# Attention among a tile's rows: scores in row strips, transposed once more with the maximum subtracted, one exponent per eight heads, values stationary in column strips

## The diff under test

The class is rewritten, and with it the order of the work in the three stages.

- Queries and keys are kept twice, once with the odd and once with the even heads' features at zero (`queries_by_parity`, `keys_by_parity`), so that a strip of 32 features gives one head at a time. Queries are scaled by 0.25. In each strip one feature row of the other parity is 1 in the keys (`marker`).
- The scores of a step are 8 matmuls over 32 feature rows (four strips, two parities). VectorE takes the negative maximum per row and head and writes it into a tile that is zero but for those columns; TensorE turns it (`tensor_max`), and VectorE adds it to the queries (`vector_queries`). Where the keys have a 1, the second score product then subtracts the maximum.
- That second product, `scoresT`, has keys and queries exchanged, so it comes out transposed, as the heads' product wants it, and ScalarE takes one exponent over all eight heads (`scalar_exp`).
- The heads' product has values as stationary operand in strips of 32 columns, and the same product with ones gives the sums; the result is feature by row (`tensor_out`), and VectorE divides (`vector_out`).
- A step's score block holds the scores of step n and the transposed scores of step n-1, in two halves, so that two strips of one double bank's bank don't run at once; between the halves TensorE waits for its own first half. In the relative stage the heads' product of step n-2 stands between the halves.
- Only the first group's queries and keys are projected ahead of the steps; those of the other groups are made in steps of the loop (`prepare`), at least two steps ahead of their use.
- The divided heads come out feature by row, as the output projection wants them, so that its input's transposes go (relative and expert stage); in the latent stage two transposes turn them back (`rows`).

The core of the diff; the removed methods stand in the listing above:

```diff
+    def vector_tables(self):
+        k, dve, n = self.k, self.k.nc.vector, self.n
+        for tile in self.top:
+            dve.memset(tile[:], 0.0).then_inc(self.cleared.tick(), 1)
+        for tile in self.values:
+            dve.memset(tile[:], 0.0).then_inc(self.cleared.tick(), 1)
+        dve.memset(self.ones[:], 0.0).then_inc(self.cleared.tick(), 1)
...
+        dve.tensor_reduce(self.parity[:], self.head_mask[:].rearrange("p (a e) -> p e a", e=2), AX.X, ALU.add
+                          ).then_inc(self.tables_set.tick(), 1)
...
+    def scores_of(self, slot, n):
+
+        return slot[0:n].rearrange("p b (a x) -> p (b a) x", a=2)[:, :, 0:2 * n]
+
+    def tensor_scores(self, step, cols, wait_inputs, between=None):
+
+        pe, two = self.k.nc.tensor, self.two
+        parts = []
+        if self.halves(step):
+            n, c = self.width_of(step // 2), step % 2
+            slot = two.claim(pe, ("scores", step))
+            wait_inputs(step // 2)
+            parts.append((slot, n, 0, lambda rows, e, c=c, cs=cols(step // 2): (self.q[rows, c, e, cs],
+                                                                               self.keys[rows, c, e, cs])))
+        if self.halves(step - 1):
+            n, c = self.width_of((step - 1) // 2), (step - 1) % 2
+            slot = two.claim(pe, ("scoresT", step - 1))
+            pe.wait_ge(*self.one.emptied(("max", step - 1)))
+            parts.append((slot, n, 1, lambda rows, e, c=c, n=n, cs=cols((step - 1) // 2): (
+                self.keys[rows, c, e, cs], self.q_max[(step - 1) % 2][rows, e, 0:n])))
...
+        for first in range(2):
             if self.mask is not None:
...
+                for slot, n, turned, _ in parts:
+                    fixed, moving = (self.hidden, self.idents) if turned else (self.idents, self.hidden)
+                    for b in range(2):
+                        pe.matmul(self.scores_of(slot.t, n)[:, 2 * b + (first ^ turned), :], fixed[0:n, 0, 0:n],
+                                  moving[0:n, 0:2, 0:n], start=True, stop=False)
+            if first:
+                if between is not None:
+                    between()
+                pe.wait_ge(*self.strips_done.now())
+            for e in range(2):
+                for b in range(2):
+                    for slot, n, turned, operands in parts:
+                        j = 2 * b + (first ^ turned)
+                        fixed, moving = operands(slice(j * self.STRIP, (j + 1) * self.STRIP), e)
+                        last[turned] = pe.matmul(self.scores_of(slot.t, n)[:, j, e * n:(e + 1) * n], fixed, moving,
+                                                 start=self.mask is None, stop=self.mask is None or e == 1)
+            if not first:
+                last[parts[-1][2]].then_inc(self.strips_done.tick(), 1)
+        for slot, _, turned, _ in parts:
+            last[turned].then_inc(slot.full, 1)
+
+    def tensor_max(self, step):
+        pe, n = self.k.nc.tensor, self.width_of(step // 2)
+        bank = self.one.claim(pe, ("max", step))
+        pe.wait_ge(*self.two.emptied(("scores", step)))
+        for e in range(2):
+            ins = pe.transpose(bank.t[:, e * n:(e + 1) * n], self.top[step % 2][0:n, e * P:(e + 1) * P],
+                               self.k.ident[0:n, 0:n])
         ins.then_inc(bank.full, 1)
...
+        for col, weight in ((0, lambda j, e: v[0:n, self.JS * c + j, e * self.STRIP:(e + 1) * self.STRIP]),
+                            (P, lambda j, e: self.ones[0:n, e, :])):
+            for e in range(2):
+                for j in range(self.JS):
+                    ins = pe.matmul(bank.t[j * self.STRIP:(j + 1) * self.STRIP, col:col + n], weight(j, e),
+                                    self.pT[step % 3][0:n, 2 * j + e, 0:n], start=(e == 0), stop=(e == 1))
...
     def scalar_exp(self, step):
...
+        act.activation(self.pT[step % 3][0:n, :, 0:n].rearrange("p (j e) t -> p j e t", e=2),
+                       self.scores_of(self.two.tile(("scoresT", step)), n).rearrange("p j (e t) -> p j e t", e=2),
+                       ACT.Exp).then_inc(self.two.free(("scoresT", step)), 1)
...
+    def vector_queries(self, step, cols):
+
+        dve, n, key = self.k.nc.vector, self.width_of(step // 2), ("max", step)
         dve.wait_ge(*self.one.full(key))
+        if step >= 2:
+            dve.wait_ge(*self.two.full(("scoresT", step - 2)))
+        dve.tensor_tensor(self.q_max[step % 2][:, :, 0:n],
+                          self.one.tile(key)[:, 0:2 * n].rearrange("p (e t) -> p e t", e=2),
+                          self.q[:, step % 2, :, cols(step // 2)], ALU.add).then_inc(self.one.free(key), 1)
+
+    def vector_out(self, step, dst):
...
+        dve.reciprocal(inverse[:, 0:n], self.one.tile(key)[:, P:P + n]).then_inc(self.inverse_done.tick(), 1)
+        dve.wait_ge(*self.inverse_done.at(step + 1))
+        dve.tensor_tensor(dst, self.one.tile(key)[:, 0:n], inverse[:, 0:n], ALU.mult).then_inc(self.one.free(key), 1)
```

The order in the latent stage, TensorE and VectorE (ScalarE's has the exponent of step n-1, the values and the projections' copies):

```diff
+            for name, m in PROJ:
+                project(name, 0, m)
+            for n in range(2 * B + 3):
+                att.tensor_scores(n, cols, wait_inputs)
+                if att.halves(n - 2):
+                    att.tensor_out(n - 2)
+                if att.halves(n) and n % 2 == 0:
+                    values(n // 2)
+                if att.halves(n):
+                    att.tensor_max(n)
+                if last_of(n) >= 0:
+                    rows(last_of(n))
+                prepare(n, project)
+                if last_of(n) >= 0:
+                    k.nxt.tensor(last_of(n), one)
...
+            for n in range(2 * B + 3):
+                if att.halves(n):
+                    att.vector_max(n)
...
+                    att.vector_queries(n, cols)
+                if att.halves(n - 2):
...
+                    att.vector_out(n - 2, heads[b % 2][:, half, :])
+                prepare(n, project)
+                if last_of(n) >= 0:
+                    b = last_of(n)
+                    dve.wait_ge(*one.full(("rows", b)))
+                    dve.tensor_tensor(k.x[0:T, b, :], k.x[0:T, b, :], one.tile(("rows", b))[0:T, 0:D],
+                                      ALU.add).then_inc(one.free(("rows", b)), 1)
+                    dve.wait_ge(*one.emptied(("rows", b)))
                     k.nxt.vector(b)
```

More of the change, by code:

```diff
@@ L1058, in __init__ @@
         self.head_mask, self.head_mask_loaded = s.plain("head_features")
[L1059 to L1062, removed]
+        self.q, self.keys = (s.sb(f"{name}_by_parity", [P, DC, 2, B * T]) for name in ("queries", "keys"))
@@ L1088, in tensor_scores @@
             if self.mask is not None:
[L1089 removed]
+                if step == 0:
                     pe.wait_ge(*self.mask_set.at(2))
[L1091 to L1103 removed]
@@ L1167, in vector_out @@
[L1167 to L1177 removed]
+        if step == 0:
+            dve.wait_ge(*self.cleared.at(2))
@@ new lines, in tensor @@
+            for name, m in PROJ:
+                project(name, 0, m)
+            for n in range(2 * B + 4):
+                if att.halves(n) or att.halves(n - 1):
+                    att.tensor_scores(n, cols, wait_inputs, lambda: heads(n))
+                else:
+                    heads(n)
+                if at(n, 0) >= 0:
+                    values(at(n, 0))
+                if att.halves(n):
+                    att.tensor_max(n)
+                if at(n, 4) >= 0:
+                    out(at(n, 4))
+                prepare(n, project)
+                if at(n, 5) >= 0:
+                    k.nxt.tensor(at(n, 5), one)
@@ L2786, in tensor @@
-            for i in range(TILES):
-                pe.wait_ge(*one.emptied(("oT", i)))
+                for c in range(DC):
+                    pe.wait_ge(*one.emptied(("lnT", g, c)))
+            for name, m in PROJ:
+                project(name, 0, m)
+            for n in range(2 * TILES + 2):
+                att.tensor_scores(n, cols, wait_inputs)
+                if att.halves(n - 2):
+                    att.tensor_out(n - 2)
+                if att.halves(n) and n % 2 == 0:
+                    values(n // 2)
+                if att.halves(n):
+                    att.tensor_max(n)
+                prepare(n, project)
@@ L2788, in tensor @@
+            for step in range(2 * TILES):
+                pe.wait_ge(*one.emptied(("out", step)))
             pe.wait_ge(*wp_loaded.at(1))
```

684 lines of the change are left out of this document (338 added, 346 removed).

## The computation

```python
attn = jnp.einsum('bhqd,bhkd->bhqk', q, k) / sqrt(16)     # masked where the block has a mask
attn = jax.nn.softmax(attn, axis=-1)
out = jnp.einsum('bhqk,bhkd->bhqd', attn, v)
```

## The kernel as it stood

| | |
|---|---|
| time, median of 3 runs | 3989.87 us (3984.15 to 3995.61) |
| the profiled execution: its time, its span | 3988.01 us, 3986.7 us |
| TensorE busy (share of the span), records | 3149.3 us (79%), 23290 |
| VectorE busy | 2140.1 us (54%) |
| ScalarE busy | 1488.2 us (37%) |
| GpSimd busy | 645.0 us (16%) |
| granted TensorE clock, mean | 0.887 |
| chain that ended last, TensorE's share | 58% |

### One profiled run, no edit

The page is one execution under the profiler, slowest core; times in us unless marked ns, Lnnn a source line. Parts: engine busy times, 40 slices in busy tenths (PEclk is TensorE's granted clock), DMA queues, the critical chain, the costliest instruction groups (busy, mean ns, idle before and its releaser), DMA issues.

```text
span 3986.7 us, 61874 instructions
## 1 busy us (share of the span) xinstructions
PE 3149.3 (79%) x23290; PEld 2489.3 (62%) x23302; DVE 2140.1 (54%) x5101; ACT 1488.2 (37%) x4414; POOL 645.0 (16%) x512
## 2 busy tenths in 40 slices
PE   6996584887999998488788867835964869999996
PEld 3664473555878876355566655634862658787885
DVE  4666402565666666722567765652434764555554
ACT  1111032443444444411344444403532435555552
POOL 2332202000322322000000000022012002232231
PEclk9998697877999999698888889957987989999998
DMA  2001283001000000000000000023311010000000
GB/s 83 1 1 64 76 261 113 1 1 63 12 13 9 14 9 23 27 10 1 29 17 17 16 12 1 1 74 95 111 40 38 1 50 13 11 10 12 9 5 25
DMA packets 94133, 136.56 MB, mean 34 GB/s; under 512 B 14898, under 2 KB 72186, under 8 KB 93712
## 3 DMA queue, kind: packets, MB, share of 16 engines
q1 hardware_dynamic: 87696, 124.65, 9.8%
q0 software_dynamic: 6144, 7.96, 0.7%
HBM read 116.44 MB, written 18.02 MB: 34 GB/s over the span
## 4 chain that ended last, share of the span: by engine, by line
PE 58%; issue 15%; DVE 13%; ACT 5%; POOL 5%; DMA 3%; POOLq 1%; SPq 0%; ACTq 0%; DVEq 0%
PE bank L380 37%; PE bank L1448 4%; PE scores L1086 3%; PE scores L1422 3%; PE bank L1113 3%; PE bank L1434 2%; PE bank L1843 2%; PE bank L1101 1%; DVE keys_by_head L1136 1%; DVE o L614 1%; POOL L_expert_in L897 1%; POOL rstd L244 1%; POOL gathered L913 1%; POOL o L649 1%; PE scores L1811 1%
## 5 line engine op out<-in xcount | busy, mean ns | idle before, releaser
L1696 POOL TENSOR_TENSOR probs<-probs,softmax_small 100x722 f32<-100x722 f32 x256 | 352.9, 1399 | 891.3 <-DVE softmax_small L1632 891.3
L380 PE MATMUL bank<-Wv_hi,context_hi_lo 128*128 128x512 f32 (+3 forms) x960 | 321.1, 382 | 45.3 <-DVE context_hi_lo L1568 35.5
L1125 ACT ACTIVATE probs<-scores,softmax_small 100x100 f32<-100x100 f32 (+2 forms) x720 | 239.7, 360 | 276.7 <-DVE softmax_small L1151 276.7
L380 PE MATMUL bank<-context_hi_lo,Wk_hi 128*128 128x362 f32 x1152 | 316.6, 356 | 3.7 <-DVE probsT L1992 3.7
L244 POOL TENSOR_TENSOR rstd<-rstd,minus_half 100x4 f32<-100x4 f32 x56 | 56.8, 1014 | 1475.7 <-DVE rstd L231 1475.4
L380 PEld LDWEIGHTS bank<-context_hi_lo,Wk_hi 128*128 128x128 f32 x1152 | 200.4, 189 | 44.4 <-DVE probsT L1992 4.7
L380 PEld LDWEIGHTS bank<-Wv_hi,context_hi_lo 128*128 128x128 f32 (+1 forms) x960 | 174.1, 186 | 83.0 <-issue 52.3
L1434 PE MATMUL bank<-ident,probs 100*128 100x100 f32 (+1 forms) x1536 | 175.4, 257 | 27.9 <-DVE kT L1591 14.3
L1434 PEld LDWEIGHTS bank<-ident,probs 100*128 100x128 f32 (+1 forms) x1536 | 158.7, 152 | 54.7 <-DVE kT L1591 19.2
L380 PE MATMUL bank<-context_hi_lo,Wk_lo 128*128 128x362 f32 x576 | 188.9, 328 | 0.0
L1537 ACT ACTIVATE probs<-probs,softmax_small 100x361 f32<-100x361 f32 x256 | 150.0, 589 | 101.6 <-DVE softmax_small L1621 101.6
(11 more groups left out here) (387 smaller groups left out, 7265.5 us busy)
## 6 DMA issues: line engine op xcount, KB each, us to landing
w<-in_L_ffn_W SPq DMA_DIRECT2D x32, 1024.0 KB, 6.5
contextT<-in_ctxT SPq DMA_DIRECT2D x64, 361.0 KB, 2.9
w<-in_L_ffn_moe_w SPq DMA_DIRECT2D x16, 1024.0 KB, 9.2
L_expert_in<-zero SPq DMA_DIRECT2D x8, 500.0 KB
expert_in<-L_expert_in SPq DMA_DIRECT2D x8, 500.0 KB
L_expert_out<-expert_out SPq DMA_DIRECT2D x8, 500.0 KB
L_xattn_Wq<-in_L_xattn_Wq SPq DMA_DIRECT2D x2, 1024.0 KB
L_xattn_Wo<-in_L_xattn_Wo SPq DMA_DIRECT2D x2, 1024.0 KB
```

The costliest lines, as they stand in the source:

```text
L380: ins = pe.matmul(out, lhsT, rhs, start=(i == 0), stop=(i == len(pairs) - 1))
L1125: ins = act.activation(p[0:n, h, 0:n], S[:, h // 4, h % 4, :], ACT.Exp, bias=sm[0:n, 1, h:h + 1], scale=0.25, accum_out=sm[0:n, 2, h:h + 1])
L1696: pool.tensor_tensor(p, p, inv.unsqueeze(2).broadcast_to([T, 2, S2]), ALU.mult).then_inc(normalised.tick(), 1)
```

## Timing with the edit

Faster: a run takes 2.6% less time than it did.

The changed kernel takes 3885.27 us (median of 4 runs, 3878.11 to 3888.92) beside 3987.45 for the kernel before: a ratio of 0.9739, 95% interval 0.9717 to 0.976. The forecast was 3896, the range 3838 to 3960. The profiled execution's span is 3882.6 us, 104.1 less than before.

The account below looks back on a forecast made before the run. A chain of waits, no full engine, bounds the loops. Gains 35 + 23 + 22 in the loops and 48 ahead of them, less 18 clock and 18 unseen waits, make 92: 3988 - 92 = 3896 us, range 3838 to 3960.

Parts of the forecast that it names:

- blocks ahead of the loops: Ahead of the three loops: projections of three of four groups move into the loops, 48 us less there after new tables.
- plain step: Loop step without a projection: 4.2 us latent, 5.0 token-causal with 128 rows, 4.1 relative.
- bank stop: Even latent steps: a projection, the fifth claim on four single banks, waits for VectorE's multiplication, starting some 1.1 us later.
- Latent and relative loops: First to last scores about 175 and 173 us; gains of 35 and 22 us before clock and unseen waits.
- unseen waits: In all three loops: waits that meet unseen, 0.2 us a step, 18 us in all (bounds 0 and 0.6 a step).
- Token-causal loop: Expert stage's attention, 26 steps: 136 us against 159, gain 23; about 139 first to last scores with clock and waits.
- Its claims meet no such step: Token-causal loop: no step's single-bank claims cause the latent loop's stop; projections cost 12 x 0.5 us.
- Clock: Mean granted clock 0.92 latent, 0.97 token-causal, 0.94 relative; low steps cost 9 + 3 + 6 = 18 us.
- Rival A: In the loops everything overlaps: bank stops vanish and the clock stays high, 3850 us; chance 0.13.
- B: Loops gain almost nothing, from dearer turns and score records or longer stops; only blocks ahead go, 3940 us; chance 0.17.
- C: Granted clock stays at 0.5 in the loops; masks, strips and turns double; slower, 4107 us; chance 0.08.
- D: Row and column strips don't overlap: 64 records at 0.088 us add 4.2 us in 90 steps, 4278 us; chance 0.02.

Follow-up runs that it names:

- the control: The changed kernel run once more without any edit: 3879.34 us, ratio 0.9725.
- the early masks: Against the changed kernel, a score block's first four masks issued before the wait for the addition of queries and maximum: 3861.22 us, ratio 0.968.
- the uneven step's order: Against the changed kernel, 64-row scores and 128-row transposed scores meeting in one token-causal step issued part by part, not alternating: 3865.95 us, ratio 0.969.

## Looking back

### Why the prediction was right

The blocks ahead of the loops, the plain step and the bank stop came out as forecast. That the loops' sum did too is in part luck: first to last, the prediction expected 175, 139 and 173 us with its clock and waits; they took 165.0, 143.7 and 164.2 (157.8, 143.7 and 167.0 in the control). Latent and relative loop were taken too long, the token-causal one too short, and the misses largely cancel: the loops' gain net of clock and waits was forecast at 35 + 23 + 22 - 18 - 18 = 44 us and measured at 48.4. Point by point, forecast and profile:

- *Blocks ahead of the loops:* 48 us; 46.7. The records that went take 15.9 + 16.2 + 15.7 = 47.8 us on the chain.
- *The plain step:* 4.2, 5.0 and 4.1 us; 4.17, 4.90 and 5.10, and 4.08. Score strips 0.024 us apart (taken 0.0217, the figure of column strips), masks 0.09 (taken 0.1), a turn about 0.1: the last mask pair starts at 739.54, the first strip at 739.80, two masks of about 0.09 later. The run without masks confirms the sum.
- *The bank stop:* 1.1 us; 1.39 in the row, and the step 1.7 shorter once it was taken away. Eight latent steps with everything: 24 x 5.3 / 3 = 42.4 forecast, 41.96 measured.
- *Latent and relative loops:* 10 and 9 us under the expected 175 and 173. The first eight latent steps, in which the stops and the norm hardly occur yet, took 38.1 us, not 42.4, and the unseen waits did not come. The relative sum also has a slip: its items add up to 10.9 us per eight steps (two stops of 2.43, 2.25, 4 x 0.4, 2 x 0.5, 1.2), not 9.9, some 3 us.
- *Token-causal loop:* 139 us; 143.7. This is the term that was mis-sized, a gain of 3.9 us where 15 were forecast after clock and waits. "Its claims meet no such step" is true, but the uneven step was not seen: 9.2 us for two widths in one block and the low clock that came with them. The first two steps took 7.1 and 7.4 us, at 0.50 and 0.64. And the loop before was taken too long, 26 steps of 6.1 from a single pair; its 25 steps took 147.7, 5.9 each.
- *Clock:* 0.92, 0.97, 0.94 taken; 0.91, 0.90, 0.90. What sets it was not understood: the prediction took a mean over loops, while it falls at certain places (behind TensorE's idle time in the latent norm step, in the uneven step, at the loops' start; in the relative loop the places are open).
- *Unseen waits:* 18 us. No run shows them as a term of every step; the one large wait not in the sum is the uneven step.
- *Not forecast:* 7 us behind the last steps.

Rival A (3850) asked for the stops to vanish and the clock to stay: as changed they don't. The edits that take them away, together with the early masks and the uneven step's order, gave 3829. B fails on the strips' spacing, C on the clock of 0.9, D on four strips at work at once.

### What to carry to other kernels

Where buffers are claimed in turn, count the claims of a step against the number of buffers: the one too many waits for the first one's reader, and the work behind it waits too. A short wait for a slow helper engine can cost more than its length if TensorE stands idle with it, as in the latent loop here: look at the granted clock of the steps behind it, and move the helper's answer one step later. It is no general cure: in the relative loop the same move left the clock low. Issue strips of one shape side by side, and those of an odd tile apart from them. When a total fits, compare its parts: here three misses largely cancelled.

### What was not expected of the hardware

- Strips with 64 and with 128 stationary columns in turn start 0.11 to 0.21 us apart at the full clock, alike ones 0.024; with the low clock that set in there, two blocks of 16 took 8.5 us in place of 2.0 (part by part).
- Records for different row strips start in another order than they have in the program.
- In the latent loop the granted clock halved behind 2.2 us without TensorE work in a 6.07 us step, stayed low for up to seven steps, and kept full where a projection lay near or the idle time was taken away; three small products more in each step did not prevent it.
